# A new hand-written order for every engine in a one-layer vision transformer with delta-rule attention, and a tail in three groups

## The edit

The same steps as before are called on PE in another order throughout; so are DVE's, ACT's and POOL's, but for what the third group adds. What the new lists do, in the order of the run:

- The alpha and beta products, the token rows and the softplus move to the very start, between the first projections. From there on the projections, the copies and the taps are interleaved differently with the pairs' small products, on all engines.
- In the last pair's part, all taps and `gated(0)` come before DVE's elimination of pair 3, `gates(0, 3)` before PE's `replicate` of it, `first_out(1)` before `output_half(0)`, and both `o_trans` of pair 2 behind both `output_half`.
- POOL takes `o_scale` and `o_normed` in another order, with `k_norm(3)` behind `o_normed(1, 1)`.
- The tail has three groups, (0, 1), (2, 3) and (4). The residual sums of tiles 0 to 3 are on POOL, that of tile 4 on DVE. Three stores: tiles 0 and 1, tiles 2 and 3, tile 4.

```diff
-GROUPS = ((0, 1), (2, 3, 4))
+GROUPS = ((0, 1), (2, 3), (4,))
...
 def group_of(n):
-    return 0 if n < len(GROUPS[0]) else 1
+    return n // 2
...
-            n0 = len(GROUPS[0])
-            sp.wait_ge(res_made, n0)
-            sp.dma_start(out[0:n0 * P, :].rearrange("(n p) d -> p n d", p=P), res[:, 0:n0, :]).then_inc(stored, 16)
+            def store_pair(g):
+                t = out[2 * g * P:2 * (g + 1) * P, :].rearrange("(n p) d -> p n d", p=P)
+                sp.dma_start(t, res[:, 2 * g:2 * g + 2, :]).then_inc(stored, 16)
+            sp.wait_ge(res_made, 2)
+            store_pair(0)
             sp.wait_ge(res_made, 3)
-            sp.dma_start(out[2 * P:3 * P, :], res[:, 2, :]).then_inc(stored, 16)
             sp.wait_ge(late_res_made, 1)
-            sp.dma_start(out[3 * P:4 * P, :], res[:, 3, :]).then_inc(stored, 16)
+            store_pair(1)
             sp.wait_ge(late_res_made, 2)
             sp.dma_start(out[4 * P:NTOK, :], res[0:TAIL, 4, :]).then_inc(stored, 16)
...
 def late_norm2(n):
-                dve.wait_ge(rs_made[1], 2)
+                dve.wait_ge(rs_made[1], group_of(n) + 1)
```

More of the change, by code:

```diff
@@ L288, in vit_layer @@
         hr_made = sem("hr_made")
-        hq_made = [sem(f"hq_made{g}") for g in range(2)]
+        hq_made = [sem(f"hq_made{g}") for g in range(3)]
         qT_done = sem("qT_done")
@@ L576, in _ @@
             tap0(3, 0)
-            exp_alpha()
             copy_xp(0, 0, 1)
-            exp_beta()
+            silu(0, 0)
             copy_xp(0, 1, 1)
-            silu(0, 0)
             silu(2, 0)
             silu(3, 0)
+            silu(1, 0)
+            copy_xp(1, 0, 1)
+            copy_xp(1, 1, 1)
+            tap0(1, 1)
+            square_q(1, 0)
+            square_q(0, 0)
             tap0(0, 1)
-            copy_xp(1, 0, 1)
-            silu(1, 0)
-            copy_xp(1, 1, 1)
@@ L603, in _ @@
-            tap0(0, 2)
             tap0(4, 0)
             silu(1, 1)
+            silu(0, 1)
+            copy_xp(0, 0, 2)
+            copy_xp(0, 1, 2)
             copy_xp(1, 0, 2)
+            silu(2, 1)
+            copy_xp(1, 1, 2)
+            copy_xp(2, 0, 2)
+            square_q(0, 1)
+            tap0(0, 2)
+            copy_xp(2, 1, 2)
+            copy_xp(3, 0, 2)
             silu(3, 1)
-            copy_xp(1, 1, 2)
             tap0(1, 2)
-            square_q(0, 1)
-            copy_xp(2, 0, 2)
+            copy_xp(4, 0, 1)
@@ L627, in _ @@
[L627 to L631, removed]
-            silu(3, 2)
[L633 to L640, removed]
+            copy_xp(1, 1, 3)
+            tap0(4, 1)
+            copy_xp(2, 0, 3)
+            silu(2, 2)
+            tap0(0, 3)
@@ L641, in _ @@
+            silu(1, 2)
+            copy_xp(2, 1, 3)
+            tap0(1, 3)
+            square_o(0, 0)
+            square_o(1, 0)
+            silu(3, 2)
             copy_o(1, 0)
             copy_o(0, 0)
-            silu(4, 1)
-            copy_p(0, 1)
[L645 to L651, removed]
+            copy_xp(3, 0, 3)
+            tap0(2, 3)
@@ L652, in _ @@
+            copy_xp(4, 0, 2)
+            square_q(1, 2)
+            square_q(0, 2)
+            silu(4, 1)
+            copy_xp(3, 1, 3)
+            copy_p(1, 1)
+            copy_xp(4, 1, 2)
+            tap0(4, 2)
+            tap0(3, 3)
+            silu(0, 3)
+            copy_p(0, 1)
             copy_xp(4, 0, 3)
-            tap0(3, 3)
+            silu(4, 2)
+            copy_xp(4, 1, 3)
+            tap0(4, 3)
             gate(0, 0)
-            silu(1, 3)
-            silu(4, 2)
-            square_o(0, 1)
@@ L658, in _ @@
-            copy_xp(4, 1, 3)
-            copy_o(0, 1)
-            gate(1, 0)
+            gate(0, 1)
+            gate(1, 0)
+            silu(2, 3)
+            square_o(0, 1)
+            copy_o(0, 1)
+            silu(1, 3)
+            square_o(1, 1)
+            gate(1, 1)
             square_q(0, 3)
-            tap0(4, 3)
-            square_o(1, 1)
+            silu(3, 3)
             copy_o(1, 1)
[L665 to L668, removed]
+            copy_p(0, 2)
@@ L1340, in _ @@
             centre(1, 1)
+            inverse(2, 1)
             late_norm2(3)
             late_norm2(4)
+            centre(2, 1)
         @block.tensor
@@ L1628, in _ @@
             project(4, 0, 0)
+            q_norm(0, 0)
+            project(4, 1, 0)
             q_norm(1, 0)
-            q_norm(0, 0)
+            project(0, 0, 2)
+            replicate(1, 0)
             replicate(0, 0)
-            replicate(1, 0)
-            project(4, 1, 0)
-            project(0, 0, 2)
             project(0, 1, 2)
@@ L1650, in _ @@
-            project(4, 0, 1)
-            z_product(0, 0)
-            z_product(1, 0)
-            project(3, 1, 2)
-            q_norm(0, 1)
-            q_norm(1, 1)
-            replicate(0, 1)
-            replicate(1, 1)
-            project(4, 1, 1)
-            project(0, 0, 3)
+            project(3, 1, 2)
+            z_product(1, 0)
+            q_norm(1, 1)
+            v_trans(0, 0)
+            project(4, 1, 1)
+            replicate(1, 1)
+            q_norm(0, 1)
+            replicate(0, 1)
@@ L1680, in _ @@
             scores(1, 2)
             scores(0, 2)
-            project(3, 1, 3)
+            v_trans(0, 1)
+            gather(1, 2)
+            p_product(1, 1)
             gather(0, 2)
-            gather(1, 2)
-            v_trans(0, 1)
+            p_product(0, 1)
             z_product(1, 1)
+            project(4, 1, 2)
+            q_norm(0, 2)
+            q_norm(1, 2)
+            v_trans(1, 1)
+            project(4, 0, 3)
+            replicate(0, 2)
             inverse_round(0, 0, 1)
-            project(4, 1, 2)
@@ L1689, in _ @@
-            p_product(1, 1)
-            q_norm(1, 2)
             replicate(1, 2)
             inverse_round(1, 0, 1)
-            q_norm(0, 2)
-            replicate(0, 2)
-            v_trans(1, 1)
-            project(4, 0, 3)
+            project(4, 1, 3)
             inverse_round(0, 1, 1)
-            inverse_round(1, 1, 1)
             gates(0, 0)
             inverse_round(0, 2, 1)
-            project(4, 1, 3)
+            inverse_round(1, 1, 1)
+            gates(1, 0)
+            gates(0, 1)
```

514 lines of the change are left out of this document (255 added, 259 removed).

## The program it belongs to

```python
h = tokens(x)                                         # (16, 37, 256)
q, k, v = [silu(causal_conv4(h @ W)) for W in (Wq, Wk, Wv)]   # 8 heads, 128/128/64
q, k = l2norm(q), l2norm(k)
beta = 2 * sigmoid(h @ Wb); alpha = exp(-exp(A_log) * softplus(h @ Wa + dt_bias))
# per head and token, state S (64 x 128):
#   S = alpha * (S - beta * (S k) k^T) + beta * v k^T ;  o = S q
o = o * rsqrt(mean(o*o) + eps) * o_norm_w * silu(h @ Wg)
h = layernorm(h + o @ Wo)
f = int8_matmul(round(h / s), weight_q) * s * weight_scale + bias   # s = max|h| / 127 by token
out = layernorm(h + f)
```

## The kernel as it stood

| | |
|---|---|
| median of 3 runs | 186.8 us (185.65, 186.8, 189.59) |
| the profiled execution | 186.0 us, span 184.2 us |
| PE busy | 162.7 us (88%) |
| DVE busy | 140.5 us (76%) |
| ACT busy | 79.2 us (43%) |
| POOL busy | 41.4 us (22%) |
| granted TensorE clock | 0.964 of full speed on average |

### One profiled run, no edit

The page is one execution under the profiler, slowest core; times in us unless marked ns, Lnnn a source line. Parts: engine busy times, 40 slices in busy tenths (PEclk is TensorE's granted clock), DMA queues, the critical chain, the costliest instruction groups (busy, mean ns, idle before and its releaser), DMA issues.

```text
span 184.2 us, 6436 instructions
## 1 busy us (share of the span) xinstructions
PE 162.7 (88%) x2688; PEld 120.7 (66%) x2688; DVE 140.5 (76%) x354; ACT 79.2 (43%) x154; POOL 41.4 (22%) x47
## 2 busy tenths in 40 slices
PE   7999998989977999999999989989999987996320
PEld 3777766667645685777788668768788875883110
DVE  0112498999899997998899899798889780777782
ACT  2000788955478325165851225641003451325512
POOL 8200000005100051000068400006302864212600
PEclk9999999999999999999999999999999999999555
DMA  5999960000000000000000000000000000000004
GB/s 130 298 303 278 374 218 0 4 0 2 5 0 0 4 4 4 0 4 2 4 4 4 4 4 4 0 5 5 4 4 4 4 4 4 2 0 2 0 0 132
DMA packets 7043, 8.37 MB, mean 45 GB/s; under 512 B 1455, under 2 KB 5503, under 8 KB 7015
## 3 DMA queue, kind: packets, MB, share of 16 engines
q1 hardware_dynamic: 6389, 7.87, 13.8%
q10 hardware_dynamic: 626, 0.10, 0.3%
HBM read 7.36 MB, written 0.61 MB: 43 GB/s over the span
## 4 chain that ended last, share of the span: by engine, by line
PE 71%; DVE 17%; issue 6%; ACT 2%; POOL 1%; POOLq 0%; DVEq 0%; ACTq 0%
PE PA L1381 17%; DVE conv L739 5%; PE PA L1392 5%; PE PY L1519 4%; PE PA L1359 4%; PE PS L1359 3%; PE PS L1519 3%; PE PR L1468 3%; PE PR L1484 3%; PE PR L1460 2%; PE PY L1451 2%; PE PS L1451 2%; PE PR L1572 2%; PE PA L1476 2%; PE PS L1504 2%
## 5 line engine op out<-in xcount | busy, mean ns | idle before, releaser
L739 DVE SCALAR_TENSOR_TENSOR conv<-xp,tap_sb,conv 128x592 f32<-128x592 f32 x60 | 49.4, 829 | 3.6 <-ACT conv L448 3.4
L439 ACT ACTIVATE xp<-PA 128x296 f32<-128x296 f32 x40 | 16.6, 417 | 41.1 <-PE PA L1381 35.3
L360 POOL TENSOR_TENSOR kn<-n,half_c 104x16 f32<-104x16 f32 x4 | 12.6, 3141 | 80.3 <-DVE n L811 80.3
L366 POOL TENSOR_TENSOR onrm<-omean,mhalf_c 104x8 f32<-104x8 f32 x6 | 11.4, 1895 | 37.6 <-DVE omean L919 37.6
L1381 PE MATMUL PA<-hT,wq_sb 128*128 128x296 f32 x64 | 19.2, 429 | 0.7 <-ACT xp L439 0.5
L1381 PE MATMUL PA<-hT,wk_sb 128*128 128x296 f32 x64 | 18.1, 418 | 1.3 <-ACT xp L439 1.3
L448 ACT ACTIVATE conv<-xp,tap_sb 128x592 f32<-128x592 f32 x20 | 15.4, 784 | 0.2
L1381 PEld LDWEIGHTS PA<-hT,wk_sb 128*128 128x128 f32 x64 | 11.7, 190 | 5.5 <-issue 1.9
L1381 PEld LDWEIGHTS PA<-hT,wq_sb 128*128 128x128 f32 x64 | 11.2, 189 | 5.2 <-issue 2.2
L464 ACT ACTIVATE KQ<-conv 128x592 f32<-128x592 f32 x16 | 11.0, 707 | 5.0 <-DVE conv L739 3.2
L862 DVE TENSOR_TENSOR tmp<-PR,tri 104x144 f32<-104x144 f32 (+8 forms) x36 | 8.7, 240 | 3.8 <-PE PR L1468 2.4
(11 more groups left out here) (192 smaller groups left out, 332.1 us busy)
## 6 DMA issues: line engine op xcount, KB each, us to landing
x_sb<-xT SPq DMA_DIRECT2D x12, 144.0 KB, 3.3
wk_sb<-wk SPq DMA_DIRECT2D x4, 256.0 KB, 6.2
wq_sb<-wq SPq DMA_DIRECT2D x4, 256.0 KB, 6.3
wlin_sb<-wlin SPq DMA_DIRECT2D x6, 128.0 KB, 3.4
wv_sb<-wv SPq DMA_DIRECT2D x4, 128.0 KB, 6.3
wg_sb<-wg SPq DMA_DIRECT2D x4, 128.0 KB, 7.0
wo_sb<-wo SPq DMA_DIRECT2D x1, 512.0 KB, 6.9
cst<-consts SPq DMA_DIRECT2D x1, 349.0 KB, 6.2
```

The costliest lines, as they stand in the source:

```text
L360: gp.tensor_tensor(kn[v % 2][:, :], n2[:, :], half_c[:, :], ALU.pow).then_inc(kn_made, 1)
L366: gp.tensor_tensor(onrm[h][:, :], omean[h][:, :], mhalf_c[0:ROWS, :], ALU.pow).then_inc(onrm_made[h], 1)
L439: act.activation(dst[:, half * HSEQ:(half + 1) * HSEQ, 0:T], PA[:, half, 0:HTOK].rearrange("p (n t) -> p n t", t=T), ACT.Copy).then_inc(xp ...
L739: dve.scalar_tensor_tensor(y_c, xp[c][:, j:j + NSEQ * TP].rearrange("p (n t) -> p n t", t=TP)[:, :, 0:T], tap_sb[:, i:i + 1], y_c, ALU.mul ...
```

## Measured

New time over old: 0.952, so faster.

The changed kernel takes 177.8 us in the median (four runs, 176.8 to 180.9), the kernel before 186.85: a ratio of 0.952, 95% interval 0.942 to 0.961. Timed again on another occasion, six runs within 177.25 to 178.99, it takes 178.05 us, ratio 0.955 (0.952 to 0.959). Some executions of either kernel take 2 to 4 us longer at a lower mean clock, and the ratios leave out those over 1.5% above the fastest of their kernel. Forecast were 178.4 us and "faster". The first execution profiled (180.9 us) ran 6.8 us of its second stage at half the clock; so all rows of the changed kernel here are of another execution, of 179.0 us with a span of 177.2 (186.0 and 184.2 before), except where the clock itself is the subject.

A forecast was written before the change was run, and what follows sets the result against it. PE and DVE, both in-order queues nearly full, were taken as the bound, leaving only mutual waits to win. Terms -1.9 - 3.6 + 0.8 - 2.65 + 0.4 - 0.6 = -7.55 us took 186.0 to 178.4 us; range 175.0 to 185.0.

The forecast's parts named there:

- part 1: First stage, up to `sub_product(9, 3)`: DVE wins waits back, so that step starts at 128.8 us, 1.9 us earlier.
- the 5.3 us of DVE's waits: First stage: of 9.45 us in which DVE is not busy, 5.3 us were forecast to remain under the new order.
- Part 2: From `sub_product(9, 3)` to `output_half(0)`: no PE wait left, length is PE's work, 20.4 against 24.0 us, 3.6 less.
- DVE's cover: Second stage: DVE's elimination runs beside PE's products; `rhs(0, 3)` and `rhs(1, 3)` wait about 1 us for pair 2's `output`.
- Part 3: From `output_half(0)` to `last_out(1)`: transposes of pairs 2 and 3 all lie here, 0.8 us more PE work.
- Part 4: Tail from `last_out(1)`: with a third group the last `late_norm2` ends at 16.8 us against 19.4, 2.65 us less.
- The 0.4 us added for GpSimd's passes: Tail: GpSimd's residual sums slow `centre(0, 1)` and one `q_scale` on DVE, 0.4 us more.
- The stores: End of the run: three stores instead of four leave less queued on SP before the last one, 0.6 us less.
- (a): Rival, first stage: DVE's waits move and don't shrink, all 9.45 us stay; 182.6 us, chance 0.15.
- (c): Rival, first two stages: new head-of-line waits on ACT eat their 5.5 us, only the tail's 2 remain; 184 us, chance 0.13.
- (d): Rival, tail: the third group costs what it gives; 181 us, chance 0.1.
- (b): Rival: PE's clock falls in a 9.7 us stretch without wide products; 3 to 6 us low give 181 to 184; chance 0.1.

## Review

### Why the prediction was right, point by point

**What bounds the kernel, and part 1.** The reading that the two full queues lose time only by waiting for each other was right: the waits for `replicate` and `copy_xp` are gone. Forecast was 128.8 us for `sub_product(9, 3)`, measured 127.2. The term that was mis-sized is the 5.3 us of DVE's waits that I found left: 3.44 us are (106.31 - 102.87). Of the 1.6 us gained beyond the forecast, 0.25 is a first `tap` that came earlier, at 20.67, which the change does not explain: over the runs of the new order it came between 19.9 and 21.1. The work moved ahead was right (102.87 busy, 102.6 forecast). A count on DVE alone was not quite the right one: a wait of 1.4 us near 72 us costs nothing, added work near 105 us counts for the most part on either engine. What the change took away is idle time of both.

**Part 2.** The step that failed is "I find no PE wait left here, so the length is PE's work". The work was nearly right: 21.09 us busy, 20.65 forecast. The length is 23.36. The 2.27 us between are 1.7 of PE's stops for instructions (0.70, 0.70 and 0.30) and 0.6 in a wait for a round. The rest of the miss is 0.4 us more work (`first_out(1)` took 1.50 us, 149.07 to 150.57, not 1.29) and the 0.25 us by which PE was to start ahead. DVE's cover, the "about 1 us" for `rhs`, became 1.98 us of waiting for `output(1, 2)`, of which 0.70 is the stop. The 1.09 us wait for GpSimd is gone as forecast, and putting the transposes back costs 1.8 us by two times.

**Part 3** was 0.5 us instead of 0.8.

**Part 4** held in its points: 6.84 us to the scale (6.7), 10.3 to the FFN products (10.5, `ffn(2)` at 168.30), 15.25 to the last `moments` (15.3), 16.59 to the end (16.8). The 0.4 us added for GpSimd's passes is about what its two operations lost: `centre(0, 1)` 0.2, and `q_scale(0)`, 0.66 us, 0.3 more than before (0.33 at 166.02 there). Yet the end came 0.6 us ahead of 16.8 + 0.4, so either the count without them was too long or these losses lay off the path; no run shows which. **The stores** gave 0.5 us of 0.6; in the traces the count of stores by itself gives 0.2, and the rest is that the stores of tiles 0 to 2 go out earlier (before, all four issues stood between 180.54 and 182.43).

**The rivals.** (a), (c) and (d) fell with the terms above. (b) did occur, in one of the ten executions timed of the changed kernel, at about 3 us (180.9 against 176.8 to 179.0), inside its own price of 3 to 6 us; there the clock fell at 143.3 us, which the prediction had named as a sign of being wrong (before 155). But narrow products by themselves are not what brings it, since 12 us of them run at 1.00. Nor is it the new order alone: the kernel before has such executions too (190.84 us at a mean clock of 0.945), though no trace shows where in the run its clock fell.

### What to carry to other kernels

A forecast stage by stage is worth checking stage by stage: here the total came out within 0.6 us while two of its terms were 1.6 and 2.9 us off, in opposite directions, which was luck. Where two in-order engines are both nearly full, count the idle time of both and ask at each place which of them has slack; a wait may cost nothing at one place and all of it 30 us later. When PE's list is cleared of wide products for a stretch, look in its timeline for gaps called "issue" in the middle of a step: here they stood 256 records of PE's list apart and moved with the number of records ahead, and the kernel before, with wide products between its small ones, shows none.

### What was not expected of the hardware

PE can run out of instructions: with 32 matmuls of 40 columns and their weight loads in 0.62 us it stops for 0.2 to 0.97 us at records 4545, 4801 and 5057, though not in every execution at all three. With `gates(1, 3)` ahead of `output(0, 2)`, in the order with `gates` later, there is no stop at 4801; but that order ran the stretch at half the clock, so how much a wide product hides at the full clock was not measured.

The granted clock fell to 0.50, the lower of its two levels (1.2 and 2.4 GHz), for some 7 us in each of the five profiled executions in which it fell before the tail, and in each of them behind a stretch with idle time on PE. The Trainium skill (TensorE: Matmul & The Clock Gate, Part 1) makes the half rate the default that activity lifts; the rows agree as far as they go: it fell behind idle time of PE, not behind narrow products as such.
